# Eight-stage transformer block on one core: normalising moved to ScalarE in four stages, the softmax division reordered, and two smaller moves

## The chip, the cores and the metric

One core of one Trainium2 chip runs the whole program in one launch. The metric is device time in microseconds (us). The engines are PE (TensorE; PEld is its weight load), DVE (VectorE), ACT (ScalarE), POOL (GpSimd) and SP (SyncE), which issues most DMAs.

## The reference

4096 tokens (8 sequences of 512) of width 256 go through six residual steps; every step starts with a layer norm of the running x:

```python
x = x + 0.5 * ffn(layernorm(x))       # mixture of experts: 48 experts, each takes its best 128 tokens
x = x + attn(layernorm(x))            # 16 heads of 64, tanh(sim/50)*50 ahead of the softmax, 512 keys
x = x + 0.5 * ffn(layernorm(x))       # the same experts again
x = x + 0.5 * rwkv(layernorm(x))
x = x + mamba(layernorm(x))           # scan with a rotary phase that is summed over the sequence
x = x + 0.5 * rwkv(layernorm(x))      # the same weights again

def rwkv(x):                          # x_prev is x shifted by one token
    r = sigmoid((mu_r*x + (1-mu_r)*x_prev) @ W_r)
    k = (mu_k*x + (1-mu_k)*x_prev) @ W_k
    return r * (square(relu(k)) @ W_v)

# inside mamba, between its projections and its scan:
dt = softplus(dt_raw + dt_bias); lam = sigmoid(lam_raw); theta = u @ theta_w
B = rmsnorm(B_raw, bcB_scale) + B_bias;  C = rmsnorm(C_raw, bcC_scale) + C_bias
phi = cumsum(mean(dt) * theta);  B, C = rope(B, phi), rope(C, phi)
```

## The kernel before

The kernel is written by hand, stage after stage: router and experts (moe_a), heads (norm and q, k, v projections), attention, router and experts again (moe_b), RWKV (rwkv_a), mamba's projections, a stage between, mamba's scan, RWKV again (rwkv_b). In each stage every engine has its own program, and semaphores order them; nothing is planned by a scheduler. x stays in SBUF as 8 groups of 512 tokens, each of 4 tiles of 128 tokens by 256. `Fori` is a hardware loop on an engine; `for` is unrolled. `wait_at` waits for a count that may hang on the loop's register.

**Norm** (a class used by several stages). For each group DVE takes the moments (`moments_of`, L202, L206, L209: variance plus eps), POOL raises the variance to -1/2 (`root`, L218), DVE subtracts the mean and multiplies (`normalise`, L241, four instructions), PE transposes the result (`turn`, L251) and ACT copies it out of PSUM (`keep`, L260). Routers, RWKV, heads and mamba's projections use it.

**Routers.** Over the 8 groups: norm, store xn (SP, L359), transpose, logits (PE L512, copied by ACT at L554). DVE then picks each expert's candidates in four `lead` passes (L422, L424), and from their results the final 128 (from L439). Behind the last xn store SP issues a copy of x to the accumulator (L377, moe_a alone), twelve weight fetches (L302, L303) and a store of zeros (L384). The experts' first gather waits for the stage's last DMA.

**RWKV.** Per group n: DVE mixes x with its shifted self (`mix`: step_back L1374, mixed L1378); PE makes pk (L1454), transposes group n+1, makes pr (L1462) and pv (L1468); ACT makes relu (L1429), keeps the transposed group n+1 (L260) and makes the gate, a sigmoid (L1433); DVE multiplies pk by relu (act2, L1386), does `mix(n+1)`, `moments(n+2)` and `normalise(n+2)`, then prod = pv * gate (L1394) and x += 0.5 * prod (L1397). rwkv_a also adds a second input to x (L199).

**Attention.** A batch is a sequence of 512 tokens with 8 pairs of heads; a pair has two halves. In a half PE makes two score tiles (L1243), and the values product (L1257) of the half before; ACT makes two tanh (L1216) and one exp (L1221); POOL adds the exponentials (L1195, L1199). DVE turns q and k of the next pair and copies the finished pair from pO to `raw` (`keep_raw`, L1126). Into the halves a list places extra work of the batch before, each called a use: "sums" (PE L1270 adds up the denominators of four pairs; DVE takes the reciprocal at L1131, and rounds it in two parts at L1134 and L1136), eight "spread" (PE L1274 spreads a reciprocal over a head's rows; DVE divides at L1140), four "out" (PE L1279, the output product; DVE adds to x at L1145). `px` is two PSUM banks that the uses take in turn. The first spread of each four stands one or two halves behind its sums.

**Stage between.** DVE computes softplus (up to dt, L1844), then la, tmean, v, vp, weight, w2 (L1848 to L1858), from which PE takes the cumulative sums pphi and pcum (L1789 to L1792, then shifts, L1797); then DVE scales b and c (L1862, L1864) and POOL adds their bias (L1778); DVE copies the phase from PSUM (L1868), adds pi/2 to a second copy (L1869), and reduces both to the range of the sine (`turns` L1870 and on).

**Scan.** 32 chunks in a loop in which PE is busy nearly throughout; ACT copies b and c of chunk k+2 (L2012, L2013), PE takes their `products` (L2077), and then `project`s the output of chunk k (L2117).

## Time and profile before

| | |
|---|---|
| median of 3 runs | 2605.01 us (2596.65 to 2608.81) |
| the profiled execution | 2601.28 us |
| its span, first to last instruction | 2599.6 us |
| mean granted clock of TensorE | 0.912 |
| busy, share of the span | PE 82%, DVE 61%, ACT 46%, POOL 45% |

| stage | us of the span | PE busy | DVE busy | ACT busy | POOL busy |
|---|---|---|---|---|---|
| router of moe_a | 0 to 111 | 32.26 | 90.52 | 14.46 | 11.30 |
| experts, heads | 111 to 711 | | | | |
| attention | 711 to 1424 | 635.30 | 471.71 | 490.55 | 460.69 |
| router of moe_b | 1424 to 1525 | 32.34 | 90.23 | 13.17 | 9.58 |
| experts | 1525 to 1812 | | | | |
| rwkv_a | 1812 to 1938 | 99.29 | 93.41 | 32.07 | 11.08 |
| projections | 1938 to 2096 | | | | |
| stage between | 2096 to 2192 | 21.45 | 84.14 | 24.80 | 25.79 |
| scan | 2192 to 2477 | 270.30 | 185.61 | 185.52 | 121.32 |
| rwkv_b | 2477 to 2600 | 95.40 | 85.32 | 32.04 | 8.08 |

The stages follow each other with hardly any overlap, so each has its own limit and is read by itself; a share over the whole span says little. The difference between the profiled execution's time and its span is 1.7 us of starting and ending.

### The profile page before, as it was taken

The numbers are of one execution on the slowest core, as the hardware profiler recorded it, in microseconds if no ns is written. First come the engines' busy times: TensorE is split into PE (matmuls) and PEld (weight loads), VectorE is DVE, ScalarE is ACT, GpSimd is POOL, SyncE is SP. The second block draws the span as 40 slices with busy tenths as digits, with TensorE's granted clock in tenths as the row PEclk, the third lists the DMA queues.
The fourth block names the chain that finished last, engine by engine and source line by source line (L and its number), as shares of the span: only waits on it lengthen the run. The fifth ranks groups of instructions, "written<-read, shape, count | busy, mean of one in ns | idle before, by whom it ended". The sixth has DMA issues, their size and how long they took to land. (4 is left out here: it accounts for less than half of the span.)

```text
span 2599.6 us, 50421 instructions
## 1 busy us (share of the span) xinstructions
PE 2126.9 (82%) x14924; PEld 1485.1 (57%) x14924; DVE 1589.6 (61%) x2541; ACT 1190.0 (46%) x1396; POOL 1157.1 (45%) x710
## 2 busy tenths in 40 slices
PE   4399967999769999999996459994879934999968
PEld 2299966777624444445444249994655513666646
DVE  8633335767558667866674943333765577666667
ACT  2022215666569767777681112221324424666622
POOL 1145435777758666766672124442011231444400
PEclk8599988999889999999998669997989965999989
DMA  7799934666665443443330759974201100100001
GB/s 238 297 291 304 266 73 147 192 202 187 192 120 94 81 81 73 89 83 77 66 74 17 284 180 301 303 210 97 65 22 57 57 16 25 33 28 28 25 29 49
DMA packets 513027, 328.37 MB, mean 126 GB/s; under 512 B 278816, under 2 KB 479904, under 8 KB 500256
## 3 DMA queue, kind: packets, MB, share of 16 engines
q1 hardware_dynamic: 494496, 301.95, 39.8%
q0 software_dynamic: 18432, 25.18, 5.0%
q8 instruction: 53, 0.87, 0.1%
q14 instruction: 46, 0.38, 0.0%
HBM read 230.60 MB, written 100.66 MB: 127 GB/s over the span
## 5 line engine op out<-in xcount | busy, mean ns | idle before, releaser
L1199 POOL TENSOR_TENSOR attn_total<-attn_total,attn_pr 128x1024 f32<-128x1024 f32 x128 | 308.0, 2406 | 156.6 <-ACT attn_pr L1221 148.0
L1216 ACT ACTIVATE attn_pr<-attn_pS 128x1024 f32<-128x1024 f32 x256 | 248.1, 1019 | 184.8 <-PE attn_pS L1243 184.1
L1257 PE MATMUL attn_pO<-attn_pr,attn_vs 128*64 128x512 f32 x1024 | 250.4, 609 | 14.1 <-DVE attn_raw L1126 6.9
L1221 ACT ACTIVATE attn_pr<-attn_pr 128x2048 f32<-128x2048 f32 x128 | 244.9, 1914 | 9.8
L892 POOL TENSOR_TENSOR heads_rn<-heads_ss,const_minus_half 128x16 f32<-128x16 f32 x64 | 208.2, 3266 | 77.2 <-DVE heads_ss L848 76.9
L654 PE MATMUL moe_b_pH<-moe_b_xgT,moe_b_w 128*128 128x128 f32 x1536 | 186.1, 280 | 0.0
L654 PE MATMUL moe_a_pH<-moe_a_xgT,moe_a_w 128*128 128x128 f32 x1536 | 185.0, 279 | 0.0
L654 PEld LDWEIGHTS moe_b_pH<-moe_b_xgT,moe_b_w 128*128 128x128 f32 x1536 | 177.4, 194 | 7.9 <-issue 7.9
L1195 POOL TENSOR_TENSOR attn_total<-attn_pr 128x1024 f32<-128x1024 f32 x64 | 153.9, 2405 | 61.6 <-ACT attn_pr L1221 61.3
L654 PEld LDWEIGHTS moe_a_pH<-moe_a_xgT,moe_a_w 128*128 128x128 f32 x1536 | 176.2, 193 | 7.9 <-issue 7.9
L961 PE MATMUL heads_pc<-heads_w,heads_xT 128*128 128x512 f32 x384 | 152.9, 398 | 9.3 <-DVE heads_xT_lo L841 9.3
L725 DVE TENSOR_TENSOR moe_b_hb<-moe_b_pH,moe_b_b 128x1024 f32<-128x1024 f32 x48 | 58.8, 1225 | 164.5 <-PE moe_b_pH L654 164.5
L725 DVE TENSOR_TENSOR moe_a_hb<-moe_a_pH,moe_a_b 128x1024 f32<-128x1024 f32 x48 | 58.7, 1224 | 164.1 <-PE moe_a_pH L654 164.1
L961 PE MATMUL heads_pc<-heads_w,heads_xT_lo 128*128 128x512 f32 x384 | 153.5, 400 | 0.0
L961 PE MATMUL heads_pc<-heads_w_lo,heads_xT 128*128 128x512 f32 x384 | 152.8, 398 | 0.0
L905 ACT ACTIVATE heads_qkv<-heads_pc 128x512 f32<-128x512 f32 x192 | 113.8, 593 | 84.2 <-PE heads_pc L961 84.1
L1243 PE MATMUL attn_pS<-attn_qT,attn_kT 64*128 64x512 f32 x512 | 118.0, 455 | 35.6 <-DMA attn_wo<-in_wo 34.9
L1257 PEld LDWEIGHTS attn_pO<-attn_pr,attn_vs 128*64 128x64 f32 x1024 | 65.4, 137 | 137.2 <-issue 122.4
L852 DVE TENSOR_TENSOR heads_qkv<-heads_qkv,heads_rn 128x1024 f32<-128x1024 f32 x64 | 78.4, 1226 | 75.0 <-POOL heads_rn L892 75.0
L1279 PE MATMUL attn_px<-attn_wo,attn_o 128*128 128x256 f32 x512 | 121.1, 392 | 1.7 <-DVEq L1142 1.1
L1986 POOL TENSOR_TENSOR mamba_scan_xw<-mamba_xs,mamba_weight 128x512 f32 x32 | 33.6, 1050 | 192.7 <-PE mamba_scan_p_y L2109 153.2
L1279 PEld LDWEIGHTS attn_px<-attn_wo,attn_o 128*128 128x128 f32 x512 | 96.9, 194 | 37.6 <-issue 23.4
(433 smaller groups left out, 4777.4 us busy)
## 6 DMA issues: line engine op xcount, KB each, us to landing
moe_a_w<-in_w SPq DMA_DIRECT2D x48, 1024.0 KB, 6.1
qkv<-heads_qkv SPq DMA_DIRECT2D x96, 512.0 KB, 3.3
moe_b_w<-in_w SPq DMA_DIRECT2D x48, 1024.0 KB, 6.2
attn_qk<-qkv SPq DMA_DIRECT2D x256, 128.0 KB, 3.1
attn_vs<-qkv SPq DMA_DIRECT2D x64, 256.0 KB, 2.9
moe_a_w<-in_w SPq DMA_DIRECT2D x48, 256.0 KB, 8.8
moe_b_w<-in_w SPq DMA_DIRECT2D x48, 256.0 KB, 8.6
all_x<-x SPq DMA_DIRECT2D x16, 512.0 KB, 6.3
```

Of the source, the lines that this page charges most:

```text
L654: last = pe.matmul(pH[:, v, j, :], w1[:, u, c, j * P:(j + 1) * P], xgT[:, v, c, :], start=(c == 0), stop=(c == KC - 1))
L725: dve.tensor_tensor(hb[:, u % 2], pH[:, u % 2], bias, ALU.add).then_inc(h_biased, 1)
L892: pool.tensor_tensor(rn[:, t, a], ss[:, t, a], const.minus_half[:, 0:HEADS], ALU.pow).then_inc(rn_ready, 1)
L905: act.activation(qkv[:, t, j // 2, heads, :], pc[:, j, :].rearrange("p (h d) -> p h d", d=DH), ACT.Copy).then_inc(chunk_kept, 1)
L961: last = pe.matmul(pc[:, j, :], x[:, c, tokens], by[:, c, columns], start=(c == 0 and m == 0), stop=(c == KC - 1 and m == 2))
L1195: pool.tensor_tensor(total[:, p], pr[:, b, :, 0, :], pr[:, b, :, 1, :], ALU.add).then_inc(added, 1)
L1199: pool.tensor_tensor(total[:, p], total[:, p], pr[:, b, :, j, :], ALU.add).then_inc(added, 1)
L1216: act.activation(pr[:, p % 2, :, j, :], pS[:, j % 2], ACT.Tanh).then_inc(tanh_ready, 1)
L1221: act.activation(keys, keys, ACT.Exp, scale=CLAMP * DH ** -0.5).then_inc(exp_ready, 1)
L1243: last = pe.matmul(pS[:, j % 2, v, :], keys[rows, p % 2, j * P:(j + 1) * P], queries[rows, p % 2, :], start=(k == 0), stop=(k == 2))
L1257: last = pe.matmul(pO[rows, :], vs[:, p % 4, j, rows], pr[:, p % 2, v, j, :], start=(j == 0), stop=(j == GT - 1))
L1279: last = pe.matmul(px[:, bank, 0:D], o[:, p, tokens], wo[:, p, :], start=(p == 0), stop=(p == PAIRS - 1))
```

## The change

Five edits, in separate stages:

1. Norm gets a variant (`scaled`): DVE also makes minus the mean, POOL makes the root and then minus mean times root, and ACT writes xn as Identity(scale * x + bias), four instructions (`scale`). Routers and both RWKV stages use it; heads and projections don't.
2. RWKV: the square of relu moves from DVE (pk * relu) to ACT (Square of relu). ACT's order for group n is relu(n), keep(n+1), square(n), scale(n+2), gate(n). The first two groups are peeled out of the loop.
3. Attention: `keep_raw` moves from DVE to ACT, behind the first exp of the next pair. The reciprocal stays in its PSUM bank, each sums has its own `rec_both`, the bank is freed only after the last rounding step, and the uses get a new order, in which two or three halves lie between a sums and its first spread. In the first batch, empty steps ("none") stand for uses of a batch before.
4. Stage between: scaling b and c moves ahead of la to w2; the phase's two copies move from DVE to ACT and wait for pphi alone.
5. Scan: `project(k)` moves ahead of `products(k+2)`.

```diff
@@ Norm: moments_of, root, scale @@
         wait_at(dve, self.moments_ready, n1, ready)
+        if self.scaled:
+            dve.tensor_scalar(self.minus_mean[:, u, :], self.moments[:, u, :, 0], -1.0, None, ALU.mult
+                              ).then_inc(self.mean_ready, 1)
...
+        if self.scaled:
+            pool.tensor_tensor(self.rstd[:, u, :], self.var[:, u, :], half, ALU.pow).then_inc(self.root_ready, 1)
+            wait_at(pool, self.root_ready, n + 1, ready)
+            wait_at(pool, self.mean_ready, n + 1, ready)
+            pool.tensor_tensor(self.offset[:, u, :], self.minus_mean[:, u, :], self.rstd[:, u, :], ALU.mult
+                               ).then_inc(self.rstd_ready, 1)
+            return
...
+    def scale(self, act, ready, i, u, group):
+        n1 = self.unroll * i + (u + 1)
+        wait_at(act, self.rstd_ready, n1, ready)
+        x = self.x[:, bass.ds(group, 1)].rearrange("p g t d -> p (g t) d")
+        for t in range(GT):
+            last = act.activation(self.xn[:, u, t, :], x[:, t, :], ACT.Identity, scale=self.rstd[:, u, t:t + 1],
+                                  bias=self.offset[:, u, t:t + 1])
+        last.then_inc(self.xn_ready, 1)
@@ router, DVE @@
-                    moments(0, 0)
                     for i in range(GROUPS // 2):
                         for u in range(2):
-                            if (i, u) != (last_i, 1):
-                                moments(*ahead(i, u))
-                            normalise(i, u)
+                            if i:
+                                dve.wait_ge(norm.xn_ready, 2 * i + u - 1)
+                            moments(i, u)
                         if i > 1:
                             lead(i - 2)
@@ router, ACT @@
+                    scale(0, 0)
+                    scale(0, 1)
                     norm.keep(act, ready, 0, 0)
-                    with act.Fori(0, last_i) as i:
+                    for i in range(GROUPS // 2):
                         for u in range(2):
-                            norm.keep(act, ready, *ahead(i, u))
+                            if (i, u) != (last_i, 1):
+                                norm.keep(act, ready, *ahead(i, u))
+                            if i < last_i:
+                                scale(i + 1, u)
                             keep_logits(i, u)
@@ attention @@
-        later = [((0, 0), "spread", 0), ((0, 1), "spread", 1), ((1, 0), "spread", 2), ((1, 1), "spread", 3),
-                 ((2, 0), "sums", 1), ((3, 0), "spread", 4), ((3, 1), "spread", 5), ((4, 0), "spread", 6), ((4, 1), "spread", 7),
-                 ((5, 0), "out", 0), ((5, 1), "out", 1), ((6, 0), "out", 2), ((6, 1), "out", 3)]
-        own = [((7, 0), "sums", 0)]
+        order = [((0, 0), "spread", 1, 1), ((0, 1), "spread", 2, 1), ((1, 0), "sums", 1, 1), ((1, 1), "spread", 3, 1),
+                 ((2, 1), "spread", 4, 1), ((3, 0), "spread", 5, 1), ((3, 1), "spread", 6, 1), ((4, 0), "spread", 7, 1),
+                 ((4, 1), "out", 0, 1), ((5, 0), "out", 1, 1), ((5, 1), "out", 2, 1), ((6, 0), "sums", 0, 0),
+                 ((6, 1), "out", 3, 1), ((7, 1), "spread", 0, 0)]
...
-                        dve.reciprocal(rec[:], px[:, bank, :]).then_inc(rec_made, 1)
+                        rec, both = px[:, bank, :], rec_both[:, which, :]
+                        dve.reciprocal(rec, rec).then_inc(rec_made, 1)
                         wait_at(dve, rec_made, 2 * n + which + 1, ready)
+                        dve.tensor_copy(both, rec).then_inc(rec_rounded, 1)
+                        wait_at(dve, rec_rounded, 2 * n + which + 1, ready)
+                        dve.scalar_tensor_tensor(out=both, in0=both.bitcast(F32), scalar=second[:, 0:1], in1=rec,
+                                                 op0=ALU.mult, op1=ALU.add).then_inc(rec_ready, 1)
+                        wait_at(dve, rec_ready, 2 * n + which + 1, ready)
                         dve.sem_inc(px_free, 1)
...
+                def keep_raw(n, p):
+                    m = PAIRS * n + p
+                    wait_at(act, pv_ready, m + 3, ready)
+                    if not (isinstance(n, int) and n == 0):
+                        wait_at(act, divided, m + (1 - PAIRS), ready)
+                    act.activation(raw[:, p, :], pO[:], ACT.Copy).then_inc(raw_kept, 1)
...
                             exp(m, p, a)
+                            if not a and not (isinstance(n, int) and m == 0):
+                                keep_raw(*((n, p - 1) if p else (n - 1, PAIRS - 1)))
@@ RWKV, DVE and ACT @@
                     n1 = 2 * i + (u + 1)
-                    wait_at(dve, relu_ready, n1, ready)
-                    dve.tensor_tensor(act2[:], pk[:], relu[:], ALU.mult).then_inc(act2_ready, 1)
                     if next_mix:
                         mix(*next_mix)
                     if next_norm:
                         moments(*next_norm)
-                        normalise(*next_norm)
                     wait_at(dve, gate_ready, n1, ready)
                     wait_at(dve, pv_ready, n1, ready)
...
                     if coming:
                         norm.keep(act, ready, *coming)
+                    wait_at(act, relu_ready, n1, ready)
+                    if not (isinstance(i, int) and 2 * i + u == 0):
+                        wait_at(act, pv_ready, 2 * i + u, ready)
+                    act.activation(act2[:], relu[:], ACT.Square).then_inc(act2_ready, 1)
+                    if next_norm:
+                        scale(*next_norm)
                     wait_at(act, pr_ready, n1, ready)
                     act.activation(gate[:], pr[:], ACT.Sigmoid).then_inc(gate_ready, 1)
@@ stage between @@
+                    act.wait_ge(phase_psum, 1)
+                    act.activation(phi[:, :, 0, :], phase, ACT.Copy).then_inc(phase_kept, 1)
+                    act.activation(phi[:, :, 1, :], phase, ACT.Identity, bias=half_pi[:, 0:1]).then_inc(phase_kept, 1)
...
+                    dve.wait_ge(rms_ready, 1)
+                    bc4 = bc[:].rearrange("p t (a d) -> p t a d", a=2)
+                    link(tt(bc4, halves, rms[:].unsqueeze(3).to_broadcast([P, TILES, 2, NS]), ALU.mult))
+
+                    tt(bc[:], bc[:], over_tiles(rows[:, 0:2 * NS], 2 * NS), ALU.mult).then_inc(scaled_bc_ready, 1)
+
                     link(tt(la[:], dt[:], over_tiles(neg_a[:], MH), ALU.mult))
...
                     link(tt(w2[:], dt[:], weight[:], ALU.subtract), v_ready)
...
-                    dve.wait_ge(sums_ready, 1)
-                    phase = pphi[:].rearrange("p a (t d) -> p (a t) d", d=TH)
-                    link(dve.tensor_copy(phi[:, :, 0, :], phase))
-                    link(ts(phi[:, :, 1, :], phi[:, :, 0, :], HALF_PI, None, ALU.add))
+                    dve.wait_ge(phase_kept, 2)
                     link(ts(turns[:], phi[:], 1.0 / TWO_PI, ROUND, ALU.mult, ALU.add))
@@ scan, PE @@
                             decays(k + 2, v, (t + 2) % CH, 0)
+                        project(k)
+                        if more > 1:
                             products(k + 2, v)
-                        project(k)
```

## Rows read from the trace of the kernel before

**Rows 1.** Busy time by stretch: start:end, length, then each engine, clock, DMA share, GB/s.
```profile
107.00:108.00 1.00, 0.28 (x2) 0.28 (x2) 0.35 (x2) 0.24 (x1) 0.00 (x0) 0.50 0.66 232
...
711.00:1424.00 713.00, 635.30 (x3392) 321.90 (x3392) 471.71 (x606) 490.55 (x385) 460.69 (x196) 0.95 0.40 78
...
2514.94:2527.49 12.55, 11.51 (x50) 8.37 (x49) 10.60 (x22) 4.28 (x4) 1.01 (x1) 1.00 0.12 42
```

**Rows 2.** Waits in attention, 711 to 1424: total us, times, longest.
```profile
PE attn_px L1274 <- DVE attn_rec_both L1136: 31.2, 13, 4.9
```

**Rows 3.** Timeline of PE, attention: start us, us, engine, line, operation, tiles, count.
```profile
968.78 0.47 PE L1274 MATMUL attn_px<-attn_rec_both,attn_spread 128*128 128x512 f32 x1 [1.31 <-DVE attn_rec_both L1136]
...
1054.12 0.48 PE L1274 MATMUL attn_px<-attn_rec_both,attn_spread 128*128 128x512 f32 x1 [1.31 <-DVE attn_rec_both L1136]
...
1309.24 0.47 PE L1274 MATMUL attn_px<-attn_rec_both,attn_spread 128*128 128x512 f32 x1 [1.41 <-DVE attn_rec_both L1136]
...
1334.36 0.50 PE L1274 MATMUL attn_px<-attn_rec_both,attn_spread 128*128 128x512 f32 x1
1338.26 0.49 PE L1274 MATMUL attn_px<-attn_rec_both,attn_spread 128*128 128x512 f32 x1
...
1387.08 0.73 PE L1274 MATMUL attn_px<-attn_rec_both,attn_spread 128*128 128x512 f32 x2
```

**Rows 4.** Timeline of DVE and POOL, attention, one sums.
```profile
989.11 3.35 DVE L1131 RECIPROCAL attn_rec<-attn_px 128x512 f32<-128x512 f32 x1
...
992.71 4.85 POOL L1199 TENSOR_TENSOR attn_total<-attn_total,attn_pr 128x1024 f32<-128x1024 f32 x2 [2.02 <-ACT attn_pr L1221]
992.72 2.63 DVE L1134 CAST attn_rec_both<-attn_rec 128x512 fp32r<-128x512 f32 x1 [0.26 <-issue]
995.45 2.65 DVE L1136 SCALAR_TENSOR_TENSOR attn_rec_both<-attn_rec_both,attn_second,attn_rec 128x512 fp32r<-128x512 f32 x1
```

**Rows 5.** Timeline of ACT, attention, first batch.
```profile
741.38 1.92 ACT L1216 ACTIVATE attn_pr<-attn_pS 128x1024 f32<-128x1024 f32 x2
...
745.15 1.92 ACT L1216 ACTIVATE attn_pr<-attn_pS 128x1024 f32<-128x1024 f32 x2
```

**Rows 6.** ACT's groups by form: busy us, mean ns, idle before.
```profile
L905 ACT ACTIVATE heads_qkv<-heads_pc 128x512 f32<-128x512 f32 x192 | 113.8, 593 | 84.2 <-PE heads_pc L961 84.1
L911 ACT ACTIVATE heads_sq<-heads_qkv 128x1024 f32<-128x1024 f32 x64 | 68.0, 1062 | 13.2 <-ACT heads_qkv L905 12.7
L1635 ACT ACTIVATE mamba_proj_xi<-mamba_proj_turned,mamba_proj_nrm 128x512 f32<-128x512 f32 x16 | 11.5, 776 | 0.0
```

**Rows 7.** Timeline of DVE and SP, router of moe_a.
```profile
38.86 2.89 DVE L241 TENSOR_SCALAR moe_a_router_xn<-all_x,moe_a_router_moments,moe_a_router_rstd 128x256 f32<-128x256 f32 x8
...
84.75 1.22 SPq L384 DMA_DIRECT2D x_more<-moe_a_router_zero  x1
```

**Rows 8.** Timeline of DVE and POOL, rwkv_b, one group.
```profile
2508.35 0.17 DVE L209 TENSOR_SCALAR rwkv_b_var<-rwkv_b_moments 128x4 f32<-128x4 f32 x1
2508.66 1.01 POOL L218 TENSOR_TENSOR rwkv_b_rstd<-rwkv_b_var,const_minus_half 128x4 f32<-128x4 f32 x1 [20.01 <-DVE rwkv_b_var L209]
...
2511.23 1.21 DVE L1394 TENSOR_TENSOR rwkv_b_prod<-rwkv_b_pv,rwkv_b_gate 128x1024 f32<-128x1024 f32 x1
...
2513.80 1.22 DVE L1386 TENSOR_TENSOR rwkv_b_act<-rwkv_b_pk,rwkv_b_relu 128x1024 f32<-128x1024 f32 x1
```

**Rows 9.** Timeline of DVE, POOL and PE, stage between.
```profile
2123.29 4.43 DVE L1862 TENSOR_TENSOR mamba_bc<-mamba_raw_raw,mamba_each_rms 128x4096 f32<-128x4096 f32 x1
...
2128.59 1.03 PE L1790 MATMUL mamba_each_pphi<-mamba_each_vs,const_ones 128*128 128x512 f32 x2
...
2132.26 8.81 POOL L1778 TENSOR_TENSOR mamba_bc<-mamba_bc,mamba_rows 128x4096 f32<-128x4096 f32 x1 [16.75 <-DVE mamba_bc L1864]
...
2134.14 7.47 DVE L1869 TENSOR_SCALAR mamba_each_phi<-mamba_each_phi 128x1024 f32<-128x1024 f32 x1
```

**Rows 10.** Waits in the scan, 2192 to 2477.
```profile
PE mamba_scan_p_m L2077 <- ACT mamba_scan_cT L2013: 11.0, 29, 0.4
```

More of the change, by code:

```diff
@@ L141, with __init__ @@
 class Norm:
-    def __init__(self, s, x, banks=2, lead=0, unroll=2, turned=None, eps2=None, dtype=F32, xn=None, other=None):
+    def __init__(self, s, x, banks=2, lead=0, unroll=2, turned=None, eps2=None, dtype=F32, xn=None, other=None, scaled=False):
         self.x = x
@@ L165, in __init__ @@
         self.other = other
+        self.scaled = scaled
+        if scaled:
+            self.minus_mean = s.sb("minus_mean", [P, unroll, GT])
+            self.offset = s.sb("offset", [P, unroll, GT])
         if other is not None:
@@ L1183, in _ @@
                 over_batches(dve, batch)
-                keep_raw(BATCH - 1, PAIRS - 1)
+                use(*use_at(BATCH - 1, PAIRS - 1, 1))
                 epilogue(use)
@@ L1262, in use @@
                 def use(what, n, which, number, bank):
+                    if what == "none":
+                        pe.wait_ge(px_psum, number)
+                        pe.sem_inc(px_psum, 1)
+                        return
                     wait_at(pe, px_free, number + 1, ready)
@@ L1273, in use @@
                         wait_at(pe, rec_ready, 2 * n + (which // 4 + 1), ready)
-                        last = pe.matmul(px[:, bank, :], spread[:, which % 4].rearrange("p v d -> p (v d)"), rec_both[:], start=True, stop=True)
+                        last = pe.matmul(px[:, bank, :], spread[:, which % 4].rearrange("p v d -> p (v d)"), rec_both[:, which // 4, :], start=True, stop=True)
                     else:
@@ L1315, in rwkv_stage @@
         ready = const.ready
-        norm = Norm(s, x_all, banks=1, lead=1, other=other_dram)
+        norm = Norm(s, x_all, banks=1, lead=1, other=other_dram, scaled=True)
         wr, wk, wv = s.sb("wr", [P, KC, D]), s.sb("wk", [P, KC, D]), s.sb("wv", [P, KC, D])
@@ L1423, in _, with scale, main @@
             def _(act):
-                def main(i, u, coming=None):
+                def scale(i, u):
+                    norm.scale(act, ready, i, u, 2 * i + u)
+                def main(i, u, coming=None, next_norm=None):
                     n1 = 2 * i + (u + 1)
@@ L1437, in _ @@
                 act.sem_inc(norm.xT_ready, norm.banks)
+                scale(0, 0)
+                scale(0, 1)
                 act.wait_ge(lead_clear, 1)
                 norm.keep(act, ready, 0, 0)
-                with act.Fori(0, last_i) as i:
+                main(0, 0, (0, 1), (1, 0))
+                main(0, 1, (1, 0), (1, 1))
+                with act.Fori(1, last_i) as i:
                     for u in range(2):
-                        main(i, u, ahead(i, u))
+                        main(i, u, ahead(i, u), ahead(i, u, 2))
                 main(last_i, 0, (last_i, 1))
@@ L1743, in mamba_stage @@
             ms_ready, rms_ready = r.sem("ms_ready"), r.sem("rms_ready")
+            phase = pphi[:].rearrange("p a (t d) -> p (a t) d", d=TH)
+            half_pi = r.sb("half_pi", [P, 1])
+            half_pi_set, phase_psum, phase_kept = r.sem("half_pi_set"), r.sem("phase_psum"), r.sem("phase_kept")
             dt_bias, a_log, d_row = (rows[:, 4 * NS + k * MH:4 * NS + (k + 1) * MH] for k in range(3))
@@ L1789, in _ @@
                         pe.matmul(pphi[:, k, :], const.tri[:], flat_v[:, part], start=True, stop=False)
-                        pe.matmul(pphi[:, k, :], const.ones[:], flat_vp[:, part], start=False, stop=True)
+                        last = pe.matmul(pphi[:, k, :], const.ones[:], flat_vp[:, part], start=False, stop=True)
+                    last.then_inc(phase_psum, 1)
                     pe.matmul(pcum[:], const.tri[:], flat_la, start=True, stop=True)
```

76 lines of the change are left out of this document (34 added, 42 removed).

## The prediction

> **What bounds the kernel now.** The stages hardly overlap, so I first cut the span into stages by the busy time of each stretch, and then asked in each touched stage what the limiting engine waits for. In attention PE is busy 635.30 of 713 us [rows 1], and it bounds. Among its waits one stands out, a spread that waits for the rounded reciprocal: 31.2 us in 13 times [rows 2]. The timeline of PE gives what the wait costs by batch: the first spread comes at 968.78 and, one batch on, at 1054.12, 85.34 us apart; the last batch, which has no such stalls, goes from 1309.24 to 1387.08, 77.84 us [rows 3]. So about 7.5 us of a batch are stalls. In RWKV DVE bounds, but narrowly: a group takes 12.55 us, of which PE is busy 11.51 and DVE 10.60 [rows 1], and the rest of DVE's time is the wait from variance to root and back [rows 8]. In the router of moe_a DVE's picking and the DMAs end nearly together: the last SP transfer is issued at 84.75 [rows 7], and from 107 to 108 the DMA engines are still 0.66 busy [rows 1]. The stage between is one chain on DVE, in which one instruction of some 1 us takes 7.47 us while POOL's add runs [rows 9]. In the scan PE waits 0.38 us a chunk for ACT's copy of c, 11.0 in all [rows 10].
>
> **Attention: -24 us.** The stall is a chain behind sums: reciprocal (3.35), rounding (2.63), remainder (2.65), then the spread. The last two are stretched: they run beside POOL's adds (4.85), and the rounding lasts just as long as the first, the remainder beyond the second [rows 4]. After the change the first operand of both is in PSUM, and between a sums and its first spread lie two or three halves instead of one or two. A half is 1338.26 - 1334.36 = 3.9 us with a spread in it, 3.5 without (a spread holds PE some 0.4) [rows 3], so a chain of some 5 us (3.35, and two operations of 128x512 that I take at 0.7 each, a little over ACT's 593 ns for one from PSUM [rows 6], with hand-overs) gets about 7 to 9: the stall goes. What is late next is ACT. A half costs ACT 745.15 - 741.38 = 3.77 us back to back [rows 5], a pair 7.54 to 7.66. `keep_raw` comes on top; the nearest row is a copy from PSUM of the same shape, 593 ns [rows 6], which I take at 0.5 to 0.6 net of overlap: 8.05 to 8.25 a pair. PE needs 7.4 to 7.8 for a pair with one or two spreads, and there are four such pairs in a batch (0, 2, 3, 7); the other four hold sums or out and are longer than ACT's. So the batch is PE's 77.84 plus 4 times about 0.45, 79.6 us. Six batches save about (85 - 79.6), where the batches differ by a few us: I take 5 each, 30. The last batch, without stalls now, loses 1.8. The first has few uses, is ACT's throughout and loses 8 x 0.5 = 4. Sum -24.2. Ends: -32 if the copy hides wholly, -12 if every pair, in PE's pairs too, waits for the copy ahead of its values product (behind it on ACT stand two tanh, for which the next scores wait).
>
> **Routers: +1 us.** DVE loses four instructions a group and gains one tiny one; ACT gains four Identities with scale and bias from SBUF. The nearest row is such an Identity over 512 columns, 776 ns, against 593 for a plain copy [rows 6]: the two operands cost 0.18, and 256 columns at half the difference to the 1062 of 1024 columns come to about 0.39 + 0.18, less 0.09 overlap, 0.48: 1.95 us a group. POOL's second operation adds some 0.4 to the 1.01 of the root [rows 8]. ACT's chain per group (keep, scale, logits, the turn between them) is then about 4.7 us, below DVE's picking. Worked through group by group, DVE's `lead` passes end 2.4 us sooner in moe_a, 1.1 in moe_b. But the last two xn, now written by DVE from 38.86 on and done at 41.75 [rows 7], need root, offset, scale, turn, keep and again scale one behind the other on ACT, and come about 3.2 us later. Behind their store SP has the copy of x, the weights and the zeros, and these keep the DMA engines busy until about 108 [rows 1], so that moe_a ends with the DMAs, at about +2. In moe_b there is slack, and -1 stands. Ends: -4 and +5 for both.
>
> **RWKV: +18 us, both stages.** DVE loses act2 (1.22) and everything from the end of the variance to prod (2511.23 - 2508.52 = 2.71) [rows 8]. But the scale of group n+2 stands ahead of the gate of group n on ACT, so DVE's prod(n) waits for this chain: variance(n+2), POOL's root and product (1.75: the 1.01, the 0.14 ahead of it, 0.4 for the product as in the routers, 0.2 to hand over), four Identities (1.95), gate (about 1.05 by a row of its size [rows 6]), with hand-overs 4.9 us, where 2.71 stood. Everything in the chain starts only after DVE's own moments(n+2), and behind prod DVE has x and mix(n+1): a closed loop, which nothing hides. The period becomes 12.55 - 1.22 - 2.71 + 4.9 + 0.1 (minus mean) = 13.6, that is +1.1 for each of five groups, 5.5; the first group is spared the relu's table load but has the sigmoid's behind the scale (+1.1 net), and at the end PE, which in this rhythm is some 2 us behind mix, adds these 2. Sum 8.6, about +9 a stage. Relu on ACT for the next group and its keep also queue behind the gate; mix(n+1) waits for keep, but DVE comes to it later than ACT does, so prod and x cover them (by about 0.6). Ends: +8 for both, if the chain is 0.4 shorter and the tail is hidden; +26.
>
> **Stage between: +7 us.** The two products of b and c (4.43 and the like [rows 9]) now run ahead of la to w2, so pphi is due about 9 us later, and the phase waits no longer behind the products. By the sums alone `turns` would start 1 us sooner than now (2141.6). But POOL's add of the bias, 8.81 us, follows the second product directly, and so runs beside tmean, v, vp, weight and w2. What an add of this size does to DVE is in the rows: the add of pi/2, 128x1024, took 7.47 us, from 2134.14 to 2141.61, and the POOL add ended at 2141.07; in attention likewise [rows 4, 9]. I expect DVE to stand still from tmean until about 2135.9; then 4.2 us to w2, 6.3 for pphi (2129.62 - 2123.3 [rows 9]), 2.2 for two copies on ACT: 2148.7, +7. Ends: -1 without the block, +9 with slower copies.
>
> The Trainium skill, page SBUF — State Buffer, section Who interferes with whom, says that a DVE instruction with two inputs in SBUF shares a port pair with a GpSimd instruction that reads SBUF, and that whoever comes first holds it for the whole instruction. The 7.47 us row agrees, though that instruction has one input (the page's 2-port mode); by the page as by the row the term is +7.
>
> **Scan: -11 us.** With `project(k)` first, c's copy is done before `products(k+2)` is reached, and 11.0 us of waits go [rows 10]. PE bounds the stage; project is one block of matmuls and only changes places. DVE's product with p_m is 0.9 us later in a chunk, and its residual earlier. Ends: -12, and 0 if DVE's lateness comes back at the next chunk.
>
> **Sum.** -24 + 1 + 18 + 7 - 11 = -9, from the profile's own 2601.3: 2592.3. The median is 3.7 above that execution; I add 1 for it: 2593 us.
>
> **Rivals.** (1) Faster: RWKV is not held by the chain. If ACT had the scale out before DVE reached prod (a root on POOL well under 1.75, or Identities of 1 us), PE's busy 11.5 would bound at about 11.6 a group: 12 groups by -1, so -12 instead of +18, and the sum is -39, 2563. The rows speak against it: the root alone takes 1.01 and starts 0.14 after the variance [rows 8]. Or POOL's add doesn't block: -8 more, 2585. (2) Slower: ACT becomes attention's bound. It has one copy more per pair, which waits for PE's values product, and whatever it waits is behind it added to two tanh. In 56 pairs 0.16 us more than I assumed (9/56) and the whole change is at zero; 0.39 more ((9 + 13)/56) and it is slower by over 0.5%. At 0.6 more, attention is +10 and the time 2627. For it: with the copy, ACT sets the pace of four pairs in eight; against it: PE's bare half of 3.5 us begins with two score tiles, the first about a quarter of it by my estimate, so the product is done some 2.7 us after that tile, and ACT's two tanh and exp take 3.77 from there [rows 5]: the copy finds its operand 1.1 us early. (3) The table loads stay in RWKV's loop: 1.28 each on the chain in every second group, +9 in all, 2602. Attention has a peeled batch ahead of its loop as RWKV has now, and no load in it: that speaks against.
>
> **Chances.** As worked 0.55 (2580 to 2602), rival 1 0.22, rival 2 0.13, rival 3 0.10. What a measurement tells from no change is 0.5%, 13 us. The likeliest case lies astride it (2592 is 0.5% below the median), so a little under half of it counts as faster. Faster: 0.26 + 0.20 = 0.46; slower: half of rival 2 and a little of rival 3, 0.09; same: 0.45. Range: the near end of rival 1 (2570) to the beginning of rival 2 (2612).
>
> **What would show it.** Batches 79 to 80 us apart, first spreads with no wait for the rounding; ACT's wait for scores nearly gone. RWKV's steps 13.6 us apart, ACT's gate directly behind four Identities, DVE waiting for the gate. In the stage between, a tmean or v of 8 to 9 us beside POOL's add, and `turns` at +7. In the scan no wait at L2077 and a chunk of 8.5 instead of 8.9. In moe_a the first gather 2 us later. Most dangerous to the number are the RWKV chain and ACT's pairs, the largest terms of opposite sign.

## The result, and the profile after

The changed kernel takes 2587.74 us (median of 7, 2585.84 to 2594.81) against 2605.01 (median of 7, 2596.65 to 2610.13). The ratio is 0.9938, with a 95% interval of 0.9919 to 0.9956: faster by 0.6%. The profiled execution spans 2586.3 us, against 2599.6, so the two traces differ by 13.3 us, and these can be shared out. Each stage below goes from one first instruction to the next: the experts' first transposes, heads' first projection, the first scores, the first moments of moe_b's router, moe_b's first transposes, the first moments of rwkv_a, the projections' first transpose, the first softplus step, the scan's first decays, the first moments of rwkv_b, the end.

| stage | before, us | after, us | difference | forecast |
|---|---|---|---|---|
| router of moe_a | 114.1 | 118.1 | +4.0 | +2 |
| experts, heads to the first scores | 620.2 | 620.1 | -0.1 | 0 |
| attention | 689.8 | 661.8 | -28.0 | -24 |
| router of moe_b | 104.1 | 102.8 | -1.3 | -1 |
| experts | 279.2 | 278.9 | -0.3 | 0 |
| rwkv_a | 131.2 | 139.8 | +8.6 | +9 |
| projections | 158.8 | 159.5 | +0.7 | 0 |
| stage between | 86.9 | 92.6 | +5.7 | +7 |
| scan | 296.6 | 281.9 | -14.7 | -11 |
| rwkv_b | 118.7 | 130.8 | +12.1 | +9 |

So two stages gained 43 us, and four lost 30. Each of these figures is from one profile. In nine profiles with the router of moe_a or with rwkv_b as changed (this one and those of experiments that left the stage alone), the router takes 116.3 to 118.1 us and rwkv_b 127.3 to 130.8, so a difference of 1 or 2 us in a stage says little. The busy times of these stretches (as in [rows 1]: stretch, length, PE, PEld, DVE, ACT, POOL, clock, DMA share) show how the work moved. In attention PE is busy 626 of 662 us, where it was 635 of 713 in a stretch that also held the wait for the first loads. In rwkv_a and rwkv_b VectorE's share fell to about half, and the stages still grew.

```profile
738.20:1400.00 661.80, 626.13 (x3392) 319.18 (x3392) 398.15 (x520) 516.50 (x449) 454.77 (x193) 0.99 0.40 78
...
1781.70:1921.50 139.80, 101.62 (x384) 73.52 (x384) 78.30 (x157) 48.39 (x65) 13.57 (x24) 0.85 0.17 56
...
2455.50:2586.30 130.80, 100.94 (x384) 72.50 (x384) 66.40 (x136) 48.40 (x65) 9.66 (x16) 0.88 0.10 32
```

**Attention after.** The wait of [rows 2], 31.2 us, is gone; one wait of 4.6 us near the end of the stage, for VectorE, is left. What is late now is ACT's copy: 41 short waits of the values product for it.

```profile
PE attn_pO L1296 <- ACT attn_raw L1257: 17.9, 41, 0.8
PE attn_px L1317 <- DVEq L1166: 4.6, 1, 4.6
```

The chain behind a sums, which answers to [rows 4], runs without a stretch (timeline of VectorE):

```profile
949.02 3.37 DVE L1159 RECIPROCAL attn_px<-attn_px 128x512 f32<-128x512 f32 x1 [2.58 <-PE attn_px L1313]
952.49 0.69 DVE L1161 CAST attn_rec_both<-attn_px 128x512 fp32r<-128x512 f32 x1
953.29 0.75 DVE L1163 SCALAR_TENSOR_TENSOR attn_rec_both<-attn_rec_both,attn_second,attn_px 128x512 fp32r<-128x512 f32 x1
```

From one sums 0 to the next, 946.96 to 1026.41 on PE, a batch is 79.45 us (79.6 forecast).

**RWKV after.** One group in the loop of rwkv_b (timeline; [rows 8] are the same steps before):

```profile
2539.82 0.16 DVE L219 TENSOR_SCALAR rwkv_b_var<-rwkv_b_moments 128x4 f32<-128x4 f32 x1
2540.12 1.01 POOL L228 TENSOR_TENSOR rwkv_b_rstd<-rwkv_b_var,const_minus_half 128x4 f32<-128x4 f32 x1 [12.89 <-DVE rwkv_b_var L219]
2541.41 0.20 POOL L231 TENSOR_TENSOR rwkv_b_offset<-rwkv_b_minus_mean,rwkv_b_rstd 128x4 f32<-128x4 f32 x1 [0.28 <-POOL rwkv_b_rstd L228]
2541.79 2.08 ACT L268 ACTIVATE rwkv_b_xn<-all_x,rwkv_b_offset,rwkv_b_rstd 128x256 f32 x4 [8.63 <-POOL rwkv_b_offset L231]
2543.78 1.00 ACT L1482 ACTIVATE rwkv_b_gate<-rwkv_b_pr 128x1024 f32<-128x1024 f32 x1
2545.19 1.23 DVE L1434 TENSOR_TENSOR rwkv_b_prod<-rwkv_b_pv,rwkv_b_gate 128x1024 f32<-128x1024 f32 x1 [5.21 <-ACT rwkv_b_gate L1482]
```

Variance, root, offset, four Identities, gate, prod: each follows the one before, with up to 0.41 us to hand over, and it takes 5.21 us from the end of the variance (2539.98) to prod, in which VectorE idles. The steps come 14.0 to 14.35 us apart in the loop, against 12.55.

**Stage between after.** POOL's add runs from 2110.07 to 2119.26, and tmean, 32 numbers a row, stands still beside it:

```profile
2110.07 9.19 POOL L1839 TENSOR_TENSOR mamba_bc<-mamba_bc,mamba_rows 128x4096 f32<-128x4096 f32 x1 [10.99 <-DVE mamba_bc L1914]
2110.63 0.69 DVE L1917 TENSOR_REDUCE mamba_each_tmean<-mamba_each_dt 128x32 f32<-128x512 f32 x1
2111.35 7.96 DVE L1918 SCALAR_TENSOR_TENSOR mamba_each_tmean<-mamba_each_tmean,mamba_un_unscale 128x32 f32<-128x32 f32 x1
```

The reduction just ahead of it, with one input, ran 0.69 us as before. tmean, with two inputs, ended 0.05 us after the add. The Trainium skill (SBUF — State Buffer, Who interferes with whom) says both: a reduction never contends with GpSimd, a VectorE instruction with two inputs in SBUF contends with a GpSimd instruction that reads SBUF. These two rows agree. In the same stage it does not hold for POOL's root over 128x64, 10.81 us from 2088.27: a product of two SBUF tiles of 128x512 on VectorE took 0.69 us beside it, as without it.

```profile
2092.07 0.69 DVE L1900 TENSOR_TENSOR mamba_each_e<-mamba_each_e,mamba_each_f 128x512 f32<-128x512 f32 x1
```

**Scan and router after.** A chunk takes 8.37 us instead of 8.90. In the router of moe_a the copy of x is issued at 46.29 instead of 42.19, the zeros at 89.44 instead of 84.75 [rows 7], and VectorE has done at 106.8, 2.4 us sooner than before (109.2). But the experts' first gather waits until 115.04 for DMAs (busy times from 38 and from 107):

```profile
38.00:46.30 8.30, 5.06 (x17) 2.54 (x17) 7.08 (x20) 5.95 (x11) 1.41 (x3) 0.79 0.19 64
...
107.00:112.00 5.00, 0.00 (x0) 0.00 (x0) 0.00 (x0) 0.00 (x0) 0.00 (x0) 0.50 0.94 335
```

### The profile page after: what moved, and what is told of

Its sections match the earlier page's. It is cut to its first block and busy times, and to the rows that moved or that the text cites. A ratio compares the mean times of both kernels' runs of the same rounds, so it can differ in the third digit from the quotient of the medians.

```text
span 2586.3 us, 50469 instructions
## 1 busy us (share of the span) xinstructions
PE 2117.4 (82%) x14924; PEld 1488.5 (58%) x14924; DVE 1470.1 (57%) x2363; ACT 1281.3 (50%) x1596; POOL 1155.5 (45%) x743
## 5 line engine op out<-in xcount | busy, mean ns | idle before, releaser
L1244 ACT ACTIVATE attn_pr<-attn_pS 128x1024 f32<-128x1024 f32 x256 | 247.1, 1018 | 130.8 <-PE attn_pS L1282 130.7
```

Of the source, the lines that this page charges most:

```text
L1244: act.activation(pr[:, p % 2, :, j, :], pS[:, j % 2], ACT.Tanh).then_inc(tanh_ready, 1)
```

## The experiments

All but the last two are read from one profile each, by the stages of the table; every kernel is the changed one with the edit that is shown.

**RWKV: where the scale stands.**

```diff
-                    if next_norm:
-                        scale(*next_norm)
                     wait_at(act, pr_ready, n1, ready)
                     act.activation(gate[:], pr[:], ACT.Sigmoid).then_inc(gate_ready, 1)
+                    if next_norm:
+                        scale(*next_norm)
```

> In both RWKV stages ScalarE makes the gate of group n ahead of the scale of group n+2; all else is the changed kernel. Theory (prod(n) waits for a chain from the moments of n+2 through POOL and four Identities to the gate, and that closed loop sets the rhythm of 13.5 us): the loop opens, TensorE bounds at 11.5 to 11.7 us a group; rwkv_a falls from 139.8 to about 127, rwkv_b from 130.8 to about 117, the span from 2586.3 to about 2560. Rival (ScalarE simply has too much: relu, keep, square, four Identities and gate are about 6.2 us a group, and they come late for TensorE wherever they stand): the rhythm stays above 13 us and the span within 5 us of 2586.3.

Measured: span 2572.7, rwkv_a 134.0, rwkv_b 121.0, steps 12.85 to 13.3 us apart in rwkv_b. That is neither: 15.6 us back in the two stages, but far from TensorE's bound, and still slower than before the change. The theory's loop did open, and a second one lay behind it (timeline of the first groups, and the wait over the stage):

```profile
2479.48 1.23 DVE L1437 SCALAR_TENSOR_TENSOR all_x<-rwkv_b_prod,all_x 128x1024 f32<-128x1024 f32 x1
2479.75 1.01 POOL L231 TENSOR_TENSOR rwkv_b_offset<-rwkv_b_minus_mean,rwkv_b_rstd 128x4 f32<-128x4 f32 x1 [0.28 <-POOL rwkv_b_rstd L228]
2480.79 2.07 ACT L268 ACTIVATE rwkv_b_xn<-all_x,rwkv_b_offset,rwkv_b_rstd 128x256 f32<-128x256 f32 x4 [5.15 <-POOL rwkv_b_offset L231]
...
2483.21 1.06 PE L278 MATMUL rwkv_b_turned<-const_ident,rwkv_b_xn 128*128 128x128 f32 x8 [1.74 <-ACT rwkv_b_xn L268]
...
2485.45 1.22 DVE L1414 TENSOR_TENSOR rwkv_b_step_back<-rwkv_b_xT 128x1024 f32<-128x1024 f32 x1 [4.75 <-ACT rwkv_b_xT L287]
...
DVE rwkv_b_step_back L1414 <- ACT rwkv_b_xT L287: 35.9, 8, 7.5
```

Mix, moments, root, offset, scale, TensorE's transposes, keep, and the next mix: the xn that is made now is wanted by the very next mix, so the detour over POOL and ScalarE lies in a closed loop also with the gate ahead. VectorE waits for the transposed group ahead of all eight mixes, 35.9 us in the stage and 4.75 in these rows; TensorE waits 1.74 for xn. POOL's offset took 1.01 instead of 0.20 us here and in one more of the stage's eight groups; it ended with VectorE's update of x.

**RWKV: the square alone.**

```diff
                         moments(*next_norm)
+                        normalise(*next_norm)
                     wait_at(dve, gate_ready, n1, ready)
...
-                    if next_norm:
-                        scale(*next_norm)
                     wait_at(act, pr_ready, n1, ready)
...
```

The cut lines do the same for the first two groups. The groups stay peeled out of the loop.

> In both RWKV stages normalising is back on VectorE, behind the moments; the square of relu stays on ScalarE, and so do the peeled groups. Theory (only the scale ahead of the gate cost the time, the square by itself is a gain of VectorE's 1.2 us): 11.5 to 11.7 us a group, TensorE bounds, rwkv_a about 127, rwkv_b about 117, span about 2560. Rival (the square behind relu and keep on ScalarE makes pv late, or VectorE with the normalising still bounds): 12.5 us a group as in the kernel before, rwkv_a about 132, rwkv_b about 119, span about 2567.

Measured: span 2553.9, rwkv_a 123.7, rwkv_b 112.3; steps 11.2 to 11.85 us apart in rwkv_b, and TensorE is busy 11.49 of 11.68 us there, the bound that the theory named:

```profile
2496.02:2507.70 11.68, 11.49 (x50) 8.35 (x49) 9.57 (x20) 4.00 (x5) 1.01 (x1) 1.00 0.13 45
```

The two stages give back 34.6 us, more than expected, and are 13.9 below the kernel before. So the square on ScalarE and the peeled groups together are worth about 7 us a stage, and the normalising there costs about 17. The two were not run apart: with the peeled groups ScalarE loads one table a stage, as in the changed kernel, where it loaded six before, and what part of the 7 us that is stays open.

**Stage between: POOL's add later, and without POOL.**

```diff
                     pool.wait_ge(scaled_bc_ready, 1)
+                    pool.wait_ge(v_ready, 1)
                     pool.tensor_tensor(bc[:], bc[:], over_tiles(rows[:, 2 * NS:4 * NS], 2 * NS), ALU.add
```

> In the stage between, POOL's add of the bias to b and c also waits for w2, so that it runs beside TensorE's sums instead of beside tmean to w2. Theory (the add holds VectorE's second SBUF operand for its whole length): tmean takes 0.2 instead of 7.96 us, w2 is ready 7.8 us sooner; the turns start when the add ends or the phase is copied, 5.5 to 6.5 us sooner than in the changed kernel; span about 2580. Rival (VectorE waited for something else than the add, or the add now holds the turns just as long): the turns start within 1 us of the changed kernel and the span stays at 2586.

Measured: the stage takes 86.3 us instead of 92.6, tmean 0.19 us, and the turns start just after the add ends, which now runs beside TensorE's sums:

```profile
2111.16 0.19 DVE L1919 SCALAR_TENSOR_TENSOR mamba_each_tmean<-mamba_each_tmean,mamba_un_unscale 128x32 f32<-128x32 f32 x1
...
2115.59 8.82 POOL L1840 TENSOR_TENSOR mamba_bc<-mamba_bc,mamba_rows 128x4096 f32<-128x4096 f32 x1 [16.70 <-DVE mamba_each_w L1926]
...
2124.44 1.23 DVE L1929 TENSOR_SCALAR mamba_each_turns<-mamba_each_phi 128x2048 f32<-128x2048 f32 x1 [9.00 <-ACT mamba_each_phi L1818]
```

The theory holds, and with it the forecast's reason for the loss. Even so the stage is only 0.6 us shorter than before the change. The last run, below, takes the add away from POOL.

**Router of moe_a: the copy of x ahead.**

```diff
-                    for i in range(GROUPS // 2):
+                    for i in range(GROUPS // 2 - 1):
                         for u in range(2):
                             store_xn(i, u)
                     if load:
                         sp.dma_start(acc_dram.rearrange("(a p) d -> p a d", p=P),
                                      x_dram.rearrange("(a p) d -> p a d", p=P)).then_inc(acc_set, 16)
+                    for u in range(2):
+                        store_xn(GROUPS // 2 - 1, u)
```

> In the router of moe_a SP issues the copy of x to the accumulator ahead of the last two stores of xn instead of behind them; the DMAs are the same. Theory (moe_a ends with the DMAs, which wait idle for the last xn: 0.19 to 0.39 busy from 20 to 46 us, then full to 111): the DMA engines end some 6 to 10 us sooner, VectorE's end at about 107 sets the stage, the experts' first transposes start at 111 to 113 instead of 118.1; span about 2580. Rival (the copy stands ahead of the xn stores on the same queues and only delays them, or the start hangs on VectorE): the first transposes stay at 117 to 118.

Measured: the first transposes at 110.6 us, the first gather at 107.61. From 38 to 46 us, where the DMA engines had been 0.19 busy, they are now full, and they end before VectorE does:

```profile
38.00:46.00 8.00, 3.91 (x21) 2.18 (x20) 7.28 (x21) 6.13 (x11) 1.41 (x3) 1.00 1.06 329
100.00:105.00 5.00, 1.97 (x9) 1.64 (x8) 2.16 (x10) 0.24 (x1) 0.00 (x0) 0.50 0.64 229
```

In the changed kernel the DMA end was the bound of moe_a, as forecast. The stage scatters: with the copy behind the stores nine profiles give 116.3 to 118.1 us, with it ahead three give 110.6, 111.7 and 114.0. The profile after was at the upper end, so +4.0 for moe_a is nearer +3 in the mean of those nine, against the one profile before.

**Attention: the three parts apart.** In the first, `keep_raw` goes back to VectorE, to its place in the kernel before:

```diff
                             if here:
                                 use(*here)
+                            keep_raw(*((n, p - 1) if p else (n - 1, PAIRS - 1)))
                         if coming:
                             turn_k(*coming)
...
-                            if not a and not (isinstance(n, int) and m == 0):
-                                keep_raw(*((n, p - 1) if p else (n - 1, PAIRS - 1)))
```

> Attention alone: the copy of the finished pair out of PSUM goes back to VectorE, behind the second use of the pair before and ahead of the turn of k; order of the uses and the reciprocal in PSUM stay as changed. Attention takes 661.8 us in the changed kernel, 689.8 in the one before. Theory (the copy on ScalarE costs 0.5 us in the pairs that ScalarE paces and frees VectorE of nothing that is needed): 645 to 655 us. Rival (on VectorE the copy queues behind the reciprocal of 3.35 us and TensorE's next values product waits for it): 668 to 680 us.

Measured: 681.0 us, just above the rival's range. No spread waits for the rounding, and all sixteen roundings and remainders run unstretched (0.69 and 0.75 us). But TensorE's values product waits 26.4 us in 13 times for the copy, which on VectorE stands behind the reciprocal, the turn of q and, in the new order, one more use:

```profile
PE attn_pO L1295 <- DVE attn_raw L1158: 26.4, 13, 2.9
```

In the second the uses have their old order and `FIRST_USE` is 13; in the third the reciprocal is written to SBUF:

```diff
+        rec_tile = s.sb("rec", [P, SEQ])
...
-                        rec, both = px[:, bank, :], rec_both[:, which, :]
-                        dve.reciprocal(rec, rec).then_inc(rec_made, 1)
+                        rec, both = rec_tile[:], rec_both[:, which, :]
+                        dve.reciprocal(rec, px[:, bank, :]).then_inc(rec_made, 1)
```

> Attention alone: the uses stand again where the kernel before had them (first spread two halves behind its sums), the copy stays on ScalarE and the reciprocal in PSUM. Theory A (the room that the order gives is what took the stall away): a spread waits again, 1 us or more twice a batch, 675 us or more. Theory B (that the two rounding steps have one operand in PSUM and no longer stand still beside POOL's adds is what took it away): 660 to 666 us, as in the changed kernel.

> Attention alone: the reciprocal is written to SBUF again, so that both rounding steps read SBUF; the order stays as changed and the copy on ScalarE. Both theories: the rounding and the remainder take 2.6 us again where POOL adds. Theory A (room): two to three halves, 9 to 11 us, hold the longer chain of 8.7 us as well, 660 to 666 us. Theory B (operands): the stall comes back, 675 us or more.

Measured: 658.1 us with the old order, 662.7 with the reciprocal in SBUF, against 661.8. Neither A nor B alone explains that: neither the room nor the operands are needed as long as the copy is on ScalarE, and the old order is even 3.7 us better. That points to the copy. The trace of before shows how: a sums ends on TensorE at 987.41, but VectorE comes to its reciprocal only at 989.11, after the copy of the pair and the turn of k; those 1.7 us put the rounding right under POOL's add that starts at 992.71 [rows 4]. In that trace twelve of the sixteen sums have a stretched remainder (2.65 to 2.88 us), and four of the twelve a stretched rounding too (2.6).

```profile
985.49 1.92 PE L1270 MATMUL attn_px<-attn_total,attn_column 128*32 128x512 f32 x16
...
986.28 0.69 DVE L1126 COPY attn_raw<-attn_pO 128x512 f32<-128x512 f32 x1 [0.49 <-DVE attn_o L1140]
```

The next run has the old order and the reciprocal in SBUF, and of the change only the copy on ScalarE (with a `rec_both` for each sums and the later freeing of the bank).

> Attention alone: old order of the uses and the reciprocal in SBUF; of the change only the copy on ScalarE is left (and a rec_both for each sums, with the bank freed after the last rounding). Theory now (the copy on VectorE stood ahead of the reciprocal in program order and started it 1.7 us late, into POOL's adds; without it the chain starts when the sums end and none of the two other edits is needed): 657 to 661 us, the two rounding steps at 0.43 and 0.75 us. Rival (one of the two others is needed, each hides the lack of the other): stalls of 1 to 4 us ahead of the first spreads, 668 us or more.

Measured: 657.5 us, 0.6 below the old order with the reciprocal in PSUM. VectorE starts the reciprocal as the sums end, and all sixteen roundings and remainders run clear of POOL's adds, though both read SBUF (one sums; then the tile's operations: shortest, median and longest in ns, first and last start):

```profile
985.12 0.43 DVE L1162 CAST attn_rec_both<-attn_rec 128x512 fp32r<-128x512 f32 x1
985.65 0.75 DVE L1164 SCALAR_TENSOR_TENSOR attn_rec_both<-attn_rec_both,attn_second,attn_rec 128x512 fp32r<-128x512 f32 x1
986.80 4.90 POOL L1227 TENSOR_TENSOR attn_total<-attn_total,attn_pr 128x1024 f32<-128x1024 f32 x2 [1.69 <-ACT attn_pr L1249]
...
L1162 DVE CAST attn_rec_both<-attn_rec x16: 426/427/431, 801.7 to 1365.9; 128x512 fp32r<-128x512 f32 x16
L1164 DVE SCALAR_TENSOR_TENSOR attn_rec_both<-attn_rec_both,attn_second,attn_rec x16: 750/752/753, 802.2 to 1366.4; 128x512 fp32r<-128x512 f32 x16
```

So the copy alone is worth 32.3 us, more than the 28 of all three, and the new order takes about 4 back. Without the copy on ScalarE the other two edits are worth 8.8 (681.0 against 689.8). What the reciprocal in PSUM is worth by itself, in the old order and with the copy on VectorE, no run shows; nor does one part the copy from the second `rec_both`, but in the trace before the rounding did not wait for it: it started 0.26 us after the reciprocal.

**Scan: the order back.**

```diff
-                        project(k)
                         if more > 1:
                             products(k + 2, v)
+                        project(k)
```

> Scan alone: the b-c products stand ahead of the projection again, as in the kernel before. From its first matmul to the first moments of rwkv_b the scan takes 281.9 us in the changed kernel, 296.6 before. Theory (the order alone makes the difference; the recorded waits for c, 11.0 us, count only a part of it, as TensorE must also drain before the wait): 295 to 297 us, a chunk of 8.9 instead of 8.4 us. Rival (a part of the 14.7 us is something else, the reordered stage before it for instance): 290 to 293 us.

Measured: 300.9 us, a chunk of 8.90 again. The order makes the difference; the 4 us above the expectation are mostly two chunks of 10.6 us, whose cause isn't settled. What the wait costs is seen from start to start. With the products first, in this run:

```profile
2308.34 0.38 PE L2115 MATMUL mamba_scan_p_unit<-mamba_cumT,const_pick 48*128 x4
2309.11 0.46 PE L2136 MATMUL mamba_scan_p_m<-mamba_scan_cT,mamba_scan_bT 64*128 64x128 f32 x2 [0.39 <-ACT mamba_scan_cT L2072]
2309.54 0.67 PE L2176 MATMUL mamba_scan_p_so<-mamba_scan_wout,mamba_scan_yT 128*128 128x256 f32 x2
```

and in the changed kernel:

```profile
2282.51 0.38 PE L2115 MATMUL mamba_scan_p_unit<-mamba_cumT,const_pick 48*128 x4
2282.82 2.00 PE L2176 MATMUL mamba_scan_p_so<-mamba_scan_wout,mamba_scan_yT 128*128 128x256 f32 x8
2284.75 0.48 PE L2136 MATMUL mamba_scan_p_m<-mamba_scan_cT,mamba_scan_bT 64*128 64x128 f32 x2
2285.07 0.38 PE L2112 MATMUL mamba_scan_p_unit<-const_pick,mamba_scan_cneg 48*128 48x512 bf16 x1
```

From the decays to the next block TensorE needs 0.31 us when it need not wait, since the next matmul starts before the last has ended; with the wait it was 0.77. The 0.39 that is recorded as idle thus costs 0.46, and the two products, which needed 0.43 to the next block behind the wait, need 0.32 now.

**Routers back on VectorE.** Both routers get `Norm(r, x_all)` and the loops of the kernel before, with the copy of x still ahead.

> Both routers normalise on VectorE as in the kernel before; the copy of x stays ahead of the last two stores of xn, as in the run copy_ahead, and all else is the changed kernel. Theory (with the DMAs out of the way VectorE's picking bounds, and ScalarE's normalising takes 1 to 2.4 us off it): moe_a's first transposes at 112 to 113 us instead of 110.6, and moe_b's router 1 to 1.5 us longer than 102.8. Rival (ScalarE's normalising gains nothing, since the copy ahead alone made the difference): 110 to 111 us, and moe_b within 0.5 us of 102.8.

Measured: moe_b's router 104.1 us, where twelve profiles with ScalarE's normalising give 102.1 to 102.9: it gains about 1.5 there. moe_a's transposes start at 114.3, which is inside the scatter of that stage with the copy ahead (110.6 to 114.0 and now 114.3). VectorE's last step of the picking says more: it starts at 109.0 us in the kernel before and 109.8 here, and at 105.8 to 107.2 in eleven of the twelve profiles with ScalarE's normalising, but at 109.4 in the twelfth (the last run). So there too it probably gains 2 to 3 us, but that stays open.

**What the runs add up to.** The next run joins the square alone, POOL's add later, the copy of x ahead, and attention's old order (with the reciprocal in PSUM).

> Four pieces of what the runs showed together, all in separate stages: RWKV normalises on VectorE with the square on ScalarE, POOL's bias add waits for w2, SP's copy of x goes ahead of the last xn stores, and attention has its old order with the copy on ScalarE and the reciprocal in PSUM. If the stages are independent: 2586.3 - 32.4 - 6.3 - 7.5 - 3.7 = 2536 us of span, 2538 us of time, 2.5% below the kernel before. If they are not (a stage that ends sooner only waits for the next stage's loads): 2545 us or more.

Measured, median of 5: 2531.67 us (2531.32 to 2533.4), ratio to the kernel before 0.9722, interval 0.9704 to 0.974. The span of 2529.9 is 6 us better than the sum. About half of it is RWKV, whose two stages are 35.5 us shorter than in the changed kernel; the 32.4 that had been put in was the whole span of that run, and its two stages alone gave 34.6. To within these 6 us the stages add.

The last run differs from it in the stage between, where VectorE adds the bias itself; the two passes that stood ahead of la and POOL's add go:

```diff
                     link(tt(w2[:], dt[:], weight[:], ALU.subtract), v_ready)
+                    dve.wait_ge(rms_ready, 1)
+                    bc4 = bc[:].rearrange("p t (a d) -> p t a d", a=2)
+                    link(tt(bc4, halves, rms[:].unsqueeze(3).to_broadcast([P, TILES, 2, NS]), ALU.mult))
+                    tt(bc[:], bc[:], over_tiles(rows[:, 0:2 * NS], 2 * NS), ALU.mult).then_inc(scaled_bc_ready, 1)
+                    dve.wait_ge(scaled_bc_ready, 1)
+                    tt(bc[:], bc[:], over_tiles(rows[:, 2 * NS:4 * NS], 2 * NS), ALU.add).then_inc(bias_ready, 1)
                     dve.wait_ge(phase_kept, 2)
```

> As the run of the four pieces, but in the stage between VectorE itself adds the bias of b and c, and the three passes over b and c stand behind w2, beside TensorE's sums and ScalarE's copies. Theory (POOL's add costs 8.8 us and holds VectorE's second operand, VectorE's own costs 4.4, and 13.3 us of passes cover the 8.4 us of sums and copies): the stage takes 81 to 83 us instead of 86.3, 2534 us of time. Rival (POOL's add was hidden wholly in e3_add_later, and VectorE now has 4.4 us more to do): the stage takes 86 to 88 us.

Measured, median of 5: 2528.76 us (2525.84 to 2532.27), ratio 0.9704, interval 0.9685 to 0.9722. The stage takes 81.8 us against 86.2: the three passes cover the sums, and the turns follow the third without a gap.

```profile
2090.32 4.43 DVE L1927 TENSOR_TENSOR mamba_bc<-mamba_bc,mamba_rows 128x4096 f32<-128x4096 f32 x1
2094.66 1.22 DVE L1930 TENSOR_SCALAR mamba_each_turns<-mamba_each_phi 128x2048 f32<-128x2048 f32 x1
```

Both versions beat both kernels. Their times overlap, so that the second beats the first is shown by the stage, not by the time.

## Why the prediction was right, and where its steps missed

The time lies in the range and the sign of every term came out, but the sum of -9 for a difference of -13 hides errors that cancel in part, and one of the reasons was wrong; that it came so near was partly luck.

- **Attention, -24 for -28: the wrong part was credited.** The step that failed is "the stall goes", put down to operands in PSUM and to the room between a sums and its spread. The runs with one part undone, and the one with the copy alone, show that moving the copy was enough, by leaving VectorE's queue ahead of the reciprocal. Operands and room did take the spreads' wait away without it, but with them the values product waited 26.4 us for the copy, and 8.8 us were left of the gain. The prediction counted the copy as a cost of ScalarE only and asked what it delays there; what stood behind it on VectorE it did not ask. The cost was sized well: a batch of 79.45 us for 79.6. One sign did not show: ScalarE's wait for scores was to be nearly gone, and went only from 184.1 to 130.7 us (73 and 45 times).
- **RWKV, +18 for +20.7: the mechanism held.** Scale ahead of gate, gate ahead of prod, and a loop that nothing hides: the rows after show just that. The mis-sized terms are the rhythm, 14.0 to 14.35 us in rwkv_b's loop for 13.6, and the start, where the first mix comes 9.1 us after the first moments for 7.8 before. In the loop the hand-over from gate to prod took 0.41 us in the rows above and up to 0.77; in the peeled groups 0.03 (2502.57 to 2502.60). Four Identities took 2.08 us for 1.95; the 0.39 for one in that term comes out of its own rows as 0.36. That the loop would have a twin behind it when it is opened was foreseen neither in the prediction nor in the expectation.
- **Stage between, +7 for +5.7.** POOL's add held tmean as forecast (7.96 us). The term that was too large is pphi: 5.2 us (2123.45 to 2128.67) for 6.3. The granted clock rose sooner: it was 1.00 (2.4 GHz) from 2126.7 on, where before it stayed at 0.50 (1.2 GHz) up to 2128.6, a microsecond ahead of the end.
- **Scan, -11 for -14.7.** Right in cause; the size was read from the recorded idle time, and from start to start a wait cost more than that: 0.46 us for a recorded 0.39, and the products behind it 0.43 instead of 0.32.
- **Routers, +1 for +2.7.** The DMA end held moe_a, and the copy of x behind the last xn came 4.1 us later (3.2 forecast); VectorE's passes ended 2.4 us sooner, as forecast.
- **Rivals.** None of the three occurred: the chain did set RWKV's rhythm and POOL's add did block (1), ScalarE did not become attention's bound (2), and no table load remained in RWKV's loop, but one load a stage ahead of the first gate (3).

## What to carry to other kernels

Moving an operation to an idle engine changes two queues: ask not only what it delays where it arrives, but what stood behind it where it leaves. An operation that feeds the next turn of a loop belongs on the engine that already holds its inputs; here 1.4 us on VectorE beat 2.1 us on an idle ScalarE, as POOL's offset and more hand-overs between engines came with it. And when a change has several parts in separate stages, judge it by stage: this one was 0.6% faster as a whole, and 2.8% with its losing parts mended (3.0% with the bias on VectorE).

## What the runs showed of the hardware

- A small POOL instruction waits for VectorE as well as the other way round: in the run with the gate first the product of 128x4 took 1.01 us instead of 0.20 in two of rwkv_b's eight groups, up to the end of VectorE's update of x.
- TensorE's clock in RWKV: after 1.65 us of idle time ahead of pr, the granted clock from 2532.5 to 2538 was 0.69 in the mean (0.50, or 1.2 GHz, from 2533.5 to 2535.5, and 1.00, or 2.4 GHz, from 2536.5 on), and the pr that takes 3.6 us elsewhere took 5.38; the mean clock of rwkv_b fell from 0.92 to 0.88, that of rwkv_a from 0.88 to 0.85.
- POOL's add of 128x4096 takes 8.82 us where VectorE's takes 4.43.
